# The step projection of a state-space layer, cut into four 32-row matmuls on two row groups of TensorE

## The chip, the cores and the metric

One core of one Trainium2 chip runs the whole program. The metric is the time of one execution on the device in microseconds; lower is better.

## What is computed

The reference runs two state-space (Mamba-like) layers over one sequence of 4096 tokens with 256 features, adds the input and normalises, then runs a mixture of eight experts and normalises again. All of it is float32. What the change touches is the step size `delta` in each layer's block:

```
dbc   = einsum('ble,re->blr', xb, xp_w)            # 512 channels -> 16 + 16 + 16 rows
delta = dbc[..., :16];  Bm = dbc[..., 16:32];  Cm = dbc[..., 32:]
delta = softplus(einsum('blr,er->ble', delta, dtw) + dtb)     # 16 -> 512 channels
dA    = exp(delta[..., None] * -exp(a_log))
v = 0.6 * v + delta * Bm * xb;   h = dA * h + v;   y = sum_n h * Cm
```

The "step projection" is the second product: 16 inner rows, 512 output channels, for every token.

## The kernel before

`build_mamba` runs the two layers and `build_experts` the rest; the change touches only the first, and the arrays that `kernel` lays out for it. The sequence is cut into 16 chunks of 256 tokens (`TC`), so there are 32 chunks over the two layers. The 512 inner channels are four tiles of 128. Within a chunk the scan is worked in 16 units (`NU`: four channel tiles by four blocks of 64 tokens). For each unit TensorE makes the input of the scan (`v_unit`, L755, two float32 matmuls of 512 columns into one of two buffers `pv`), VectorE runs the scan over it (`scan_unit`, L939 to L950), and GpSimd multiplies with C (`times_c`, L1047) and starts accumulating DMAs over the states (L1055, L1066, L1078). ScalarE computes the decays `da` (`exps`, L552) and all copies out of PSUM.

The order of the work is written by hand. Each engine has a list `items` of pairs (unit after which it runs, function); the list of TensorE holds, at unit 5, first `out_proj(0)` of an older chunk and then `dt_proj` of the next chunk, and so the step projection stands between `v_unit` of unit 5 and that of unit 6. Everything is done in order on an engine; engines meet at semaphores.

All products that go through the PSUM buffers `pp0` and `pp1` (one bank each, 128 partitions by 2 by 256 float32) are numbered as jobs (`job_xp`, `job_dt`, `job_u` and so on). Job n uses buffer n modulo 2, `ring` makes TensorE wait until ScalarE has read job n-2 (`proj_read`), and each job increments `proj_done` once when it is there. The step projection is two jobs: job i makes channel tiles 2i and 2i+1.

The way to the step projection: `x_proj` (L696) multiplies the 512 channels with `w_xp`, laid out for 96 output rows (`DBC`): rows 0 to 15 hold delta, 32 to 47 B (`B_ROW`), 64 to 79 C (`C_ROW`), the others zero. `dbc_copy` (L503, ScalarE) copies the 96 rows to `dbc`. Then `dt_proj` (L706) multiplies all 96 rows of `dbc` with all 96 rows of `w_dt`, of which only rows 0 to 15 are not zero. `softplus_in` (L517, L518, then L521 and L523) reads the result on ScalarE, `softplus_sum`, `correction` and `step_size` go on on VectorE (L876, L881, L889). `b_transpose` (L716) turns the 96 rows of `dbc` for `moving`, and `store_c` (L288) writes the C rows to `c_rows` in HBM, from where `load_c` (L301) spreads them over all partitions into `cb` for GpSimd.

Other matmuls that the text names: L642 (`x_transpose`), L650 (`project`), L676 (`conv`), L731 and L736 (`u_block`: four transposes into partitions 0 to 63 of a `pp` buffer, then a product of 16 stationary columns into its partitions 64 to 79), L770 (`skip_term`), L780 (`n_sum`), L799 (`out_proj`). A float32 matmul of the code shows as two instructions in the trace, each with a weight load of its own; so `dt_proj` has 8 of each per chunk.

Of the kernel before, what the change touches and what calls it, by code (L numbers as in the profile page):

```python
# [27 lines left out]
P = 128  # L28
# [5 lines left out]
N = 16  # L34
R = 16
# [11 lines left out]
HN = 8  # L47
NU = ET * NB
DBC = 96
B_ROW, C_ROW = 32, 64  # L50
U_FLOOR = 2.0 ** -80

JOBS = 14
# [57 lines left out]
def job_xp(g):  # L111

    return JOBS * g + 5

def job_dt(g, i):

    return JOBS * g + 6 + i
# [12 lines left out]
def build_mamba(nc, ins, seq):  # L131

    with ExitStack() as ctx:
        def sb(name, shape, dt=F32):
            return ctx.enter_context(nc.sbuf_tensor(name, shape, dt))

        def ps(name, shape, dt=F32):
            return ctx.enter_context(nc.psum_tensor(name, shape, dt))
# [10 lines left out]
        w_dt = sb("w_dt", [DBC, E])  # L149
# [23 lines left out]
        dbc = sb("dbc", [DBC, TC])  # L173
# [15 lines left out]
        pp = [ps(f"pp{s}", [P, 2, TC]) for s in range(2)]  # L189
# [437 lines left out]
        def _(pe):  # L627
# [3 lines left out]
            def ring(job, first):  # L631

                if first > 1:
                    pe.wait_ge(s["proj_read"], job - 1)
                return first % 2
# [63 lines left out]

            def dt_proj(g, c):  # L700
                pe.wait_ge(s["proj_read"], job_xp(g) + 1)
                for i in range(2):
                    slot = ring(job_dt(g, i), job_dt(0, i))
                    for e in range(2):
                        m = (2 * i + e) * P
                        mm = pe.matmul(pp[slot][:, e, :], w_dt[:, m:m + P], dbc[:],  # L706
                                       start=True, stop=True)
                    mm.then_inc(s["proj_done"], 1)

            def b_transpose(g, c):  # L710
                pe.wait_ge(s["proj_read"], job_xp(g) + 1)
# [93 lines left out]
            def front(g, c):  # L805
                for f in (x_transpose, x_part(0), x_part(1), conv(0), conv(1), conv(2), conv(3), x_proj, dt_proj,
                          b_transpose):
                    f(g, c)
                pe.wait_ge(s["carry_loaded"], 16 * (2 * NB))
                pe.wait_ge(s["padded"], 2 * NB)  # L810
                for b in range(NB):
                    u_block(b)(g, c)
                for f in (x_transpose, x_part(0), x_part(1), conv(0), conv(1), conv(2)):
                    f(g + 1, 1)
# [8 lines left out]
                     (4, "front", x_proj),  # L823
                     (5, "late", out_proj(0)),
                     (5, "front", dt_proj),
                     (6, "late", out_proj(1)),
                     (7, "pre", x_transpose),
# [844 lines left out]
```

## Time and profile before

| | us |
|---|---|
| three runs | 2676.28, 2679.20, 2680.70 |
| median | 2679.2 |
| the profiled execution, its own time | 2682.56 |
| the profiled execution, span from first to last instruction | 2680.7 |
| step projections, first to last start | 34.2 to 2089.6 |
| TensorE busy in the span | 2350.0 (88%) |
| VectorE, ScalarE, GpSimd busy | 1976.2, 1668.4, 1920.8 |
| mean granted TensorE clock | 0.936 |

Span and own time differ by what lies before the first and after the last instruction, 1.9 us. Busy shares are means over a first part (the layers, up to about 2125 us) and a second (the experts), which have different limits. In rows of the trace, "PE" is a matmul and "PEld" a weight load of TensorE, DVE is VectorE, ACT ScalarE, POOL GpSimd, SP SyncE; "96\*128" behind a matmul's names is the stationary operand, rows by columns. A matmul's recorded duration includes about 0.16 us in which its results still run out while the next one already streams, so costs are read from start to start and not from durations.

### The profile page before, as it was taken

To read this page: it belongs to the slowest core of one execution; us is meant where nothing else is said; L and a number is where in the kernel's file an instruction comes from. 1 tells how busy PE (TensorE), PEld (TensorE's weight loads), DVE (VectorE), ACT (ScalarE), POOL (GpSimd) and SP (SyncE) were. 2 spreads that over 40 slices of the span, in tenths; PEclk is the share of its full clock that TensorE was granted. 3 is DMA by queue.
4 is the path that set the end of the run, shared out by engine and by line. 5 is a ranking of instruction groups with operands and counts; after the bars stand their busy time and mean duration, and the time that the engine had idled before them with its cause. 6 is when DMAs were issued, how large, how long until landed. Compare 5 with 4: busy or idle time off the path is not lost. (4 is left out here: it accounts for less than half of the span.)

```text
span 2680.7 us, 31133 instructions
## 1 busy us (share of the span) xinstructions
PE 2350.0 (88%) x8292; PEld 1423.0 (53%) x8292; DVE 1976.2 (74%) x3026; ACT 1668.4 (62%) x3830; POOL 1920.8 (72%) x1045
## 2 busy tenths in 40 slices
PE   5999999999999999999999999999999866239994
PEld 3555555555555555555555555555555435226662
DVE  1788888888888888888888888888888863662212
ACT  5777777777777777777777777777777624012223
POOL 1788888888888888888887887888888870036762
PEclk8999999999999999999999999999999985569997
DMA  6588888888888889888888888888888885314455
GB/s 170 99 156 155 153 154 153 154 155 155 151 154 154 152 154 169 164 153 164 155 154 155 153 154 153 154 155 155 152 154 153 151 133 200 102 32 93 97 102 148
DMA packets 294696, 390.04 MB, mean 145 GB/s; under 512 B 16864, under 2 KB 206560, under 8 KB 294560
## 3 DMA queue, kind: packets, MB, share of 16 engines
q0 software_dynamic: 215760, 257.98, 62.6%
q1 hardware_dynamic: 77280, 130.65, 15.0%
q8 instruction: 33, 0.54, 0.1%
q10 hardware_dynamic: 1584, 0.54, 0.1%
q14 instruction: 39, 0.32, 0.0%
HBM read 124.36 MB, written 34.08 MB: 59 GB/s over the span
## 5 line engine op out<-in xcount | busy, mean ns | idle before, releaser
L1047 POOL TENSOR_TENSOR da<-da,cb 128x1024 f32<-128x1024 f32 x512 | 1371.8, 2679 | 339.5 <-DVE first L950 215.1
L945 DVE TENSOR_TENSOR_SCAN da<-da,pv 128x512 f32<-128x512 f32 x1024 | 1193.9, 1207 | 17.7
L755 PE MATMUL pv<-mv,ut 128*128 128x512 f32 x2048 | 1017.4, 619 | 107.1 <-DVE da L945 107.1
L552 ACT ACTIVATE da<-dl,rate 128x256 f32<-128x256 f32 x2048 | 845.5, 496 | 60.9 <-PE pY L780 58.4
L755 PEld LDWEIGHTS pv<-mv,ut 128*128 128x128 f32 x2048 | 374.7, 193 | 499.9 <-issue 242.6
L939 DVE TENSOR_TENSOR pv<-pv,first 128x16 f32<-128x16 f32 x512 | 90.1, 176 | 274.5 <-PE pv L755 266.1
L650 PEld LDWEIGHTS pp<-xnT,w_in 128*128 128x128 f32 x1024 | 205.6, 201 | 96.6 <-issue 68.9
L650 PE MATMUL pp<-xnT,w_in 128*128 128x256 f32 x1024 | 253.2, 392 | 4.0 <-ACT xnT L445 4.0
L676 PE MATMUL pp<-tmp,wdiag 128*128 128x256 f32 x1024 | 239.5, 381 | 0.0
L676 PEld LDWEIGHTS pp<-tmp,wdiag 128*128 128x128 f32 x1024 | 191.4, 189 | 76.9 <-issue 54.4
L1078 POOL DMA_DIRECT2D da<-da x128 | 214.5, 1676 | 24.7 <-DMA da<-da 24.2
L1055 POOL DMA_DIRECT2D da<-da x128 | 166.1, 1298 | 83.9 <-POOL da L1047 82.8
L1586 POOL DMA_INDIRECT x2s<-x_table,token x64 | 71.3, 1115 | 176.6 <-DVE gate L1535 157.4
L478 ACT ACTIVATE tmp<-pp,prm 128x256 f32<-128x256 f32 x128 | 53.5, 470 | 187.8 <-PE pp L676 187.8
L1066 POOL DMA_DIRECT2D da<-da x128 | 165.2, 1290 | 6.7 <-DMA da<-da 6.4
L1597 POOL DMA_INDIRECT x_total<-x2s,token x64 | 111.0, 1735 | 79.5 <-DVE x2s L1547 62.5
L780 PE MATMUL pY<-da,ident 128*128 128x256 f32 x512 | 135.6, 388 | 26.3 <-DMA da<-da 26.3
L912 DVE TENSOR_TENSOR mv<-tri,pD 64x1024 f32<-64x1024 f32 x128 | 153.9, 1204 | 0.3 <-issue 0.2
L1270 ACT ACTIVATE xeT<-pX 128x512 f32<-128x512 f32 x32 | 17.6, 595 | 213.0 <-PE pX L1354 213.0
L537 ACT ACTIVATE ut<-pp 80x512 f32<-80x512 f32 (+1 forms) x128 | 75.8, 592 | 104.6 <-PE pp L736 103.7
L736 PE MATMUL pp<-ut,mv 128*16 128x512 f32 x252 | 132.6, 608 | 0.1
L1547 DVE TENSOR_SCALAR x2s<-pY,gate 128x256 f32<-128x256 f32 x64 | 28.0, 479 | 133.2 <-PE pY L1383 133.2
(152 smaller groups left out, 2754.3 us busy)
## 6 DMA issues: line engine op xcount, KB each, us to landing
da<-da POOLq DMA_DIRECT2D x128, 1024.0 KB, 8.4
cb<-c_rows SPq DMA_DIRECT2D x128, 512.0 KB, 6.0
da<-da POOLq DMA_DIRECT2D x128, 512.0 KB, 6.0
da<-da POOLq DMA_DIRECT2D x128, 256.0 KB, 6.8
xo<-seq SPq DMA_DIRECT2D x32, 256.0 KB, 4.6
seq<-xo SPq DMA_DIRECT2D x32, 256.0 KB, 2.2
w<-in_w SPq DMA_DIRECT2D x16, 512.0 KB, 5.3
x_in<-seq SPq DMA_DIRECT2D x31, 256.0 KB, 2.7
```

Of the source, the lines that this page charges most:

```text
L552: ins_ = act.activation(da[et][:, :, n, :], dl[q][:, et, :].rearrange("p (b t) -> p b t", b=NB), ACT.Exp, scale=rate[c // NC][:, et, n:n + 1])
L650: mm = pe.matmul(pp[slot][:, e, :], w_in[:, k, m:m + P], xnT[q][:, k, :], start=(k == 0), stop=(k == DK - 1))
L676: mm = pe.matmul(pp[slot][:, e, :], wdiag[:, et, k, :], xb[:, et, k:k + TC], start=(k == 0), stop=(k == TAPS - 1))
L736: mm = pe.matmul(flat[slot][BT:BT + N, :], mv[from_q][from_b][:, :, BT - 1], ut[from_q][from_b][:], start=True, stop=True)
L755: mm = pe.matmul(pv[u % 2][:, h * HN:(h + 1) * HN, :], ut[q][b][:, et * P:(et + 1) * P], mv[q][b][:, h * HN:(h + 1) * HN, :], start=True, ...
L780: mm = pe.matmul(pY[:, 0:TC], ident[:], da[et][:, :, n, :], start=False, stop=(n == LEFT - 1))
L912: dve.tensor_tensor(mv[q][b][0:BT, :, :], tri[:].rearrange("p (o t) -> p o t", o=1).broadcast_to([BT, N, BT]), bT.rearrange("p (n o) -> p ...
L945: dve.tensor_tensor_scan(a[:, to], a[:, to], v[:, to], 0.0, ALU.mult, ALU.add).then_inc(s["scan_done"], 1)
L1047: pool.tensor_tensor(h, h, cb[:, b, :], ALU.mult).then_inc(s["p_done"], 1)
L1055: pool.dma_start(to[:, :, 0:N // 2, :], to[:, :, N // 2:N, :], accum_op=ALU.add).then_inc(s["halves_added"], 16)
L1066: pool.dma_start(da[et][:, :, 0:N // 4, :], da[et][:, :, N // 4:N // 2, :], accum_op=ALU.add).then_inc(s["quarters_added"], 16)
L1078: pool.dma_start(da[et][:, :, 0:N // 8, :], da[et][:, :, N // 8:N // 4, :], accum_op=ALU.add).then_inc(s["eighths_added"], 16)
```

## The change

The C rows move to 80 to 95, and rows 64 to 79 now hold a second copy of delta; for this `w_xp` has the delta weights twice, and `w_dt` has its 16 rows at 0 and again at 64. The two jobs of the step projection are made from different rows: job 0 (buffer `pp0`) from rows 0 to 31, job 1 (`pp1`) from rows 64 to 95. Rows 16 to 31 and 80 to 95 of `w_dt` are zero, so the C rows, which lie in the second group, add nothing. The four matmuls are issued alternately, one of each job, so that neighbours lie on different rows and in different banks. The numbers of columns (128 stationary, 256 moving) and of instructions stay.

```diff
-B_ROW, C_ROW = 32, 64
+B_ROW, DT_ROW, C_ROW = 32, 64, 80
+ROWS = 32
...
             def dt_proj(g, c):
                 pe.wait_ge(s["proj_read"], job_xp(g) + 1)
-                for i in range(2):
-                    slot = ring(job_dt(g, i), job_dt(0, i))
-                    for e in range(2):
-                        m = (2 * i + e) * P
-                        mm = pe.matmul(pp[slot][:, e, :], w_dt[:, m:m + P], dbc[:],
+                slots_ = [ring(job_dt(g, i), job_dt(0, i)) for i in range(2)]
+                for e in range(2):
+                    for i in range(2):
+                        m, r = (2 * i + e) * P, i * DT_ROW
+                        mm = pe.matmul(pp[slots_[i]][:, e, :], w_dt[r:r + ROWS, m:m + P], dbc[r:r + ROWS, :],
                                        start=True, stop=True)
-                    mm.then_inc(s["proj_done"], 1)
+                        if e == 1:
+                            mm.then_inc(s["proj_done"], 1)
...
-    for to, part in ((0, 0), (B_ROW, R), (C_ROW, R + N)):
+    for to, part in ((0, 0), (B_ROW, R), (DT_ROW, 0), (C_ROW, R + N)):
         w_xp[:, :, to:to + N] = x_proj[:, :, part:part + N]
     w_dt = np.zeros((NL, DBC, E), np.float32)
-    w_dt[:, 0:R, :] = a["L0_attn_dt_w"].transpose(0, 2, 1)
+    for r in (0, DT_ROW):
+        w_dt[:, r:r + R, :] = a["L0_attn_dt_w"].transpose(0, 2, 1)
```

On TensorE, in the main part of the first chunk, between the units' matmuls into `pv1` (unit 5) and `pv0` (unit 6), the order before is:

```order
L755 MATMUL pv1<-mv01,ut01 128x512 [waits s_scan_done] x2
L706 MATMUL pp0<-dbc,w_dt 128x256 [waits s_proj_read]
L706 MATMUL pp0<-dbc,w_dt 128x256
L706 MATMUL pp1<-dbc,w_dt 128x256 [waits s_proj_read]
L706 MATMUL pp1<-dbc,w_dt 128x256
L755 MATMUL pv0<-mv02,ut02 128x512 [waits s_scan_done] x2
```

and of the change:

```order
L757 MATMUL pv1<-mv01,ut01 128x512 [waits s_scan_done] x2
L707 MATMUL pp0<-dbc,w_dt 128x256 [waits s_proj_read]
L707 MATMUL pp1<-dbc,w_dt 128x256
L707 MATMUL pp0<-dbc,w_dt 128x256
L707 MATMUL pp1<-dbc,w_dt 128x256
L757 MATMUL pv0<-mv02,ut02 128x512 [waits s_scan_done] x2
```

The neighbours on both sides are the same; inside, the banks alternate, the second wait for `proj_read` is merged into the first, and the first job is complete after the third matmul instead of after the second.

## Rows read from the trace of the kernel before

**Rows 1.** The page's busy times, and TensorE in 40 equal slices of the span.

```profile
PE 2350.0 (88%) x8292; PEld 1423.0 (53%) x8292; DVE 1976.2 (74%) x3026; ACT 1668.4 (62%) x3830; POOL 1920.8 (72%) x1045
...
PE   5999999999999999999999999999999866239994
```

**Rows 2.** Groups of matmuls, whole span: names, shape, count | busy us, mean ns | idle before.

```profile
L755 PE MATMUL pv<-mv,ut 128*128 128x512 f32 x2048 | 1017.4, 619 | 107.1 <-DVE da L945 107.1
...
L736 PE MATMUL pp<-ut,mv 128*16 128x512 f32 x252 | 132.6, 608 | 0.1
...
L706 PE MATMUL pp<-dbc,w_dt 96*128 96x256 f32 x256 | 62.4, 387 | 0.5 <-ACT dbc L503 0.5
```

**Rows 3.** The longest waits, whole span: us in total, times, longest.

```profile
DVE pv L939 <- PE pv L755: 266.1, 162, 14.7
...
PE pv L755 <- DVE da L945: 107.1, 77, 3.9
```

**Rows 4.** Timeline of TensorE in one chunk: start us, length us, [idle before].

```profile
884.96 1.89 PE L799 MATMUL pD<-w_out,y 128*128 128x256 f32 x8
886.68 1.89 PE L706 MATMUL pp<-dbc,w_dt 96*128 96x256 f32 x8
888.41 1.88 PE L755 MATMUL pv<-mv,ut 128*128 128x512 f32 x4
890.13 1.89 PE L799 MATMUL pD<-w_out,y 128*128 128x256 f32 x8
...
898.02 2.24 PE L755 MATMUL pv<-mv,ut 128*128 128x512 f32 x4 [0.83 <-DVE da L945]
...
902.93 3.40 PE L755 MATMUL pv<-mv,ut 128*128 128x512 f32 x4 [2.34 <-DVE da L945]
```

**Rows 5.** Timeline of VectorE, same chunk.

```profile
890.33 0.18 DVE L939 TENSOR_TENSOR pv<-pv,first 128x16 f32<-128x16 f32 x1 [2.40 <-PE pv L755]
...
893.62 3.00 DVE L876 TENSOR_TENSOR dl<-dl,tmp 128x1024 f32<-128x1024 f32 x1
...
900.11 0.17 DVE L927 TENSOR_TENSOR first<-a,hlast 128x16 f32<-128x16 f32 x1 [1.03 <-ACT da L559]
```

**Rows 6.** Timeline of ScalarE, same chunk.

```profile
888.36 0.45 ACT L517 ACTIVATE tmp<-pp,prm 128x256 f32<-128x256 f32 x1
...
896.65 1.06 ACT L528 ACTIVATE tmp<-tmp 128x1024 f32<-128x1024 f32 x1 [1.45 <-DVE dl L876]
```

**Rows 7.** Queue of SyncE, same chunk: the C rows stored, then loaded for all partitions.

```profile
884.00 0.32 SPq L288 DMA_DIRECT2D c_rows<-dbc  x1
...
922.89 11.42 SPq L301 DMA_DIRECT2D cb<-c_rows  x4
```

**Rows 8.** Timeline of TensorE: transposes, and the product with 16 stationary columns.

```profile
893.58 0.60 PE L642 MATMUL pp<-ident,x_in 128*128 128x128 f32 x4
894.01 1.88 PE L755 MATMUL pv<-mv,ut 128*128 128x512 f32 x4
...
919.86 0.60 PE L731 MATMUL pp<-ident,tmp 128*64 128x128 f32 x4
920.39 1.04 PE L736 MATMUL pp<-ut,mv 128*16 128x512 f32 x2
921.36 1.98 PE L755 MATMUL pv<-mv,ut 128*128 128x512 f32 x4
923.18 0.60 PE L731 MATMUL pp<-ident,tmp 128*64 128x128 f32 x4
```

**Rows 9.** Weight loads of the L755 in rows 8.

```profile
921.36 0.30 PEld L755 LDWEIGHTS pv<-mv,ut 128*128 128x128 f32 x2 [0.84 <-issue]
921.90 0.19 PEld L755 LDWEIGHTS pv<-mv,ut 128*128 128x128 f32 x1 [0.24 <-issue]
922.33 0.19 PEld L755 LDWEIGHTS pv<-mv,ut 128*128 128x128 f32 x1 [0.24 <-issue]
```

**Rows 10.** Windows between step projections: us, busy (count) by engine, PEclk, DMA share, GB/s.

```profile
886.70:953.50 66.80, 63.31 (x218) 37.44 (x217) 56.06 (x82) 48.29 (x113) 54.09 (x29) 0.97 0.87 153
...
1020.80:1087.50 66.70, 62.82 (x218) 36.68 (x218) 55.98 (x84) 52.79 (x130) 54.22 (x29) 1.00 0.89 161
```

## The prediction

> **What bounds the kernel now.** I read the busy times first: TensorE is the busiest engine, nine tenths or more in all but a few slices of the first four fifths of the span [rows 1]. That alone proves nothing, so I read who waits for whom. VectorE waits for the matmuls L755 266.1 us in total, and TensorE waits for VectorE's scan 107.1 us in total [rows 3]. So neither is the bound all the time. The timelines of one chunk show when each is. TensorE runs without a gap into and out of the step projection: L799 at 884.96, L706 at 886.68, L755 at 888.41, L799 at 890.13, each beginning 1.72 or 1.73 us after the one before [rows 4]. VectorE meanwhile has stood 2.40 us until the L755 behind the step projection was done, and starts at 890.33 [rows 5]. Only later does TensorE wait for the scan, 0.83 and 2.34 us [rows 4]. So there is one loop: a stretch in which TensorE decides, ending with the L755 of unit 6, then one in which VectorE decides, then TensorE again. The step projection is in the first, on the path. Whatever it loses or gains moves unit 6's scan, and with it the rest of the chunk. The period is 66.8 us [rows 10], and there are 256 / 8 = 32 step projections [rows 2]; **each 0.1 us per chunk is 3.2 us in the total**.
>
> **Does a shift survive the VectorE stretch?** Its length is set by VectorE's scans and by two cross waits: ScalarE waits 1.45 us for VectorE's L876 [rows 6], and VectorE then 1.03 us for ScalarE's L559 [rows 5]. Both hang on L876, which is behind unit 6's scan on VectorE. A later scan moves them all. An earlier one moves them too, as ScalarE has 1.45 us of slack there. So a shift of some tenths either way passes on whole.
>
> **The change part by part.**
>
> The weight load decides between. In the trace a load begins when the matmul before it begins, and never one earlier: after the switch in [rows 9], two loads together take 0.30 us with 0.19 us each, so the second starts 0.11 us after the first, and the third starts at 921.90, when the second matmul does. If it stays so, B1's load begins only when A2 begins streaming, B1 follows 0.11 us later and overlaps A2 by the half. The starts are then A1 0, A2 0.216, B1 0.326, B2 0.542, A3 0.652, A4 0.868, B3 0.978, B4 1.194, the end 1.41 us: five steps and three loads. This lies between the bounds, and is the value that I take, because it adds nothing to what the rows show but the overlap itself.
>
> Going into and out of the small tile. The nearest row is L736, 16 columns at partitions 64 to 79, columns and not rows. The four transposes before it take 919.86 to 920.39, 0.53 us [rows 8]; the four of L642 with as many columns take 893.58 to 894.01, 0.43 us: 0.10 us lost at the entry. L736's two instructions take 920.39 to 921.36, 0.97 us, where two of L755 with as many columns take half of 1.72 us, 0.86 us [rows 4]: 0.11 us at the exit, of which about 0.02 us is L736's own short load. And the first L755 behind it cannot have its weights loaded ahead: its first step is 921.90 - 921.36 = 0.54 us against 0.43 us for the next [rows 9], 0.11 us more, so that the four take 1.82 us and not 1.72 us [rows 8]. I take the same for the step projection, with a full load of 128 columns at the entry too: 0.10 + 0.11 in, 0.09 + 0.11 out, **0.41 us per chunk**. The Trainium skill ("TensorEngine Tiling (Array Packing)", Key Properties) says that changing the tiling mode drains TensorE, and that going to another tile of the same mode does not; L736 agrees with the first half. Its bounds are 0 (a row group might need no such stop) and 0.41 us once; a stop at each change of rows is a rival below.
>
> Sum for a chunk: 0.41 + 1.41 - 1.73 = **+0.09 us**, times 32 = +2.9 us.
>
> The rest costs nothing, together. The product L696 had 96 columns and keeps them. The C rows leave from other partitions, but are stored at 884.00 and first needed by the loads at 922.89 [rows 7], 39 us later; without that cover the whole way of the C rows through HBM would show. The merged wait was long met: L706 idles 0.5 us in the whole span [rows 2]. The first job is complete after six of eight instructions instead of four. ScalarE wants it at 888.36 [rows 6], TensorE starts at 886.68: by my starts A4 ends at 0.21 + 0.87 + 0.21 + 0.16 = 1.45 us, 888.13 (the last 0.16 us is the run-out, 1.89 - 1.73 us in [rows 4]). That is cover of 0.2 us, and if it is gone ScalarE's 1.45 us of slack takes it. Nothing is queued anew on SP or POOL.
>
> The granted clock adds noise. After the wait of 2.34 us four L755 take 3.40 us against 1.88 [rows 4], and that window has a granted clock of 0.97 against 1.00 in one with a period 0.1 us shorter [rows 10]: part of the work ran at 1.2 and not 2.4 GHz after TensorE had stood. If a change falls otherwise over the chunks, up to 0.1 x 32, about 3 us, can move either way.
>
> On the profiled execution's own time this gives 2682.56 + 2.9 = 2685.5 us. It lies 3.4 us above the median of 2679.2 us; on the median the forecast is **2682 us**.
>
> **The rivals.** A measurement of this kernel can tell about 0.2%, 5.4 us, from no change; that is 0.17 us per chunk.
>
> *Full overlap, faster.* If B1's load is done before A2 starts, the stretch is 1.08 us: 0.41 + 1.08 - 1.73 = -0.24 us, -7.7 us, 2671.5 us. For it: row groups 0 and 2 hold nothing else, and B's weights have a place free. Against it: the order of loads in [rows 9]. The Trainium skill ("TensorE: Matmul & The Clock Gate", Part 3, The mechanism) states that TensorE pulls weight loads ahead of matmuls in flight where the row groups do not conflict, and that such matmuls start about 4 ns apart; by that rule the time would be this one. No row here shows two row groups.
>
> *No stop for row groups, faster.* If in and out are free, it is 1.41 - 1.73 = -0.32 us, -10.2 us, 2669 us; with full overlap too, -0.65 us, -20.8 us, 2658 us. For it: the transposes L731 have 64 stationary columns and are entered without loss (L755 at 921.36 needs 1.82 us, all told by its own first load). Against it: L736.
>
> *No overlap, slower.* The pairs run one after the other, because the array or the reads do not let float32 streams of two row groups go together, and only the stops remain: +0.41 us per chunk at the step projection, +13.1 us, 2692 us. It decides if the overlap gives back under 0.24 us of the 0.41. For it: nothing in this trace ever overlaps two matmuls' streams. Against it: the rows are disjoint and so are the banks. This is also the case in which the change does not do what it says.
>
> *A stop at each change of rows, slower.* Three more of 0.10 + 0.11: +1.04 us, +33 us, 2712 us. For it: L736 also lies beside, not on, the columns of L731. Against it: no row.
>
> **How the numbers follow.** Half overlap 0.33, full overlap 0.22, no stop 0.18 (0.07 of it with full overlap), no overlap 0.15, a stop each time 0.10, other 0.02. The likeliest gives the time, 2682 us, its own range 2677 to 2687 by the clock. The range for 8 in 10 leaves out the stop each time and most of the case at 2658: 2667 to 2693. Within 0.2%: 0.25 of the likeliest, 0.06 of full overlap and a little of the others, 0.32. Faster: no stop 0.17, most of full overlap 0.17, the rest 0.03: 0.37. Slower: 0.31.
>
> **What would show it.** In the timeline of TensorE: from the start of the step projection to the start of L757, plus what the L799 before it and the L757 behind it lose, in all 1.8 us by the forecast, 1.5 by full overlap, 2.1 by none, 2.8 by a stop each time, 1.4 or 1.1 with no stop. Starts of B's matmuls recorded right behind those of A would show overlap; a load of B before A2's start would show the pull-ahead. The stop shows as a first step of L757 of 0.54 us. The period must move from 66.8 us by the same amount; if it does not, the claim that the shift passes on is wrong, and VectorE's 2.40 us ahead of unit 6 would have swallowed it. The forecast is wrong if the stretch is outside 1.65 to 1.98 us.

## The result, and the profile after

The change is faster: 2665.78 us median of five runs (2662.04 to 2668.87) against 2679.51 us of the kernel before in the same comparison, -13.7 us, a ratio of 0.9949 with a 95% interval of 0.9935 to 0.9964. That is below the stated range of 2667 to 2693 us, and on the other side of the forecast, which had 2682 us. The interval in microseconds is -9.6 to -17.4. The profiled execution has a span of 2662.5 us, 18.2 us under that of before; it is one execution, and the medians say 13.7.

The page of the kernel after, its busy times; and the group of the step projection, by shape (columns as in [rows 2]):

```profile
PE 2335.0 (88%) x8292; PEld 1393.8 (52%) x8292; DVE 1978.9 (74%) x3026; ACT 1668.9 (63%) x3830; POOL 1920.6 (72%) x1045
```

```profile
L707 PE MATMUL pp<-dbc,w_dt 32*128 32x256 f32 x256 | 37.2, 408 | 0.6 <-ACT dbc L504 0.6
```

As many matmuls as before, but their busy time (in which two at once count once) fell from 62.4 [rows 2] to 37.2 us, while the mean of one rose. That is overlap. The waits over the whole span, to be read beside [rows 3]:

```profile
DVE pv L941 <- PE pv L757: 249.0, 162, 14.7
...
PE pv L757 <- DVE da L947: 105.6, 77, 3.7
```

VectorE waits 17.1 us less for TensorE, and TensorE waits for VectorE about as long as before (105.6 us, was 107.1): the time came out of the stretch in which TensorE decides.

The timeline of TensorE through the same chunk as [rows 4]:

```profile
878.96 1.89 PE L801 MATMUL pD<-w_out,y 128*128 128x256 f32 x8
880.78 1.13 PE L707 MATMUL pp<-dbc,w_dt 32*128 32x256 f32 x8
881.84 1.98 PE L757 MATMUL pv<-mv,ut 128*128 128x512 f32 x4
883.66 1.89 PE L801 MATMUL pD<-w_out,y 128*128 128x256 f32 x8
```

From L801 to the next L801 it is 4.70 us, and was 5.17 us. It splits into L801 to L707, 1.82 us where it was 1.72 (+0.10, the stop going in); L707 to L757, 1.06 us where it was 1.73; and L757 to L801, 1.82 us where it was 1.72 (+0.10, a weight load that is not hidden). With the prediction's sizes for the other load (0.11) and the stop going out (0.09), the 1.06 us leave **0.86 us of streaming: four steps of 0.216 us for the eight matmul instructions** (experiments 1 and 4 give the same without these sizes). In all -0.47 us a chunk.

How eight become four shows in two narrow windows. First the matmul instructions of the step projection that begin within 0.05 us of 880.78 (0.48 us covers both, and is longer than usual because they wait for their loads), then the weight loads within 0.03 us, then all loads from there to the next unit's:

```profile
880.78 0.48 PE L707 MATMUL pp<-dbc,w_dt 32*128 32x256 f32 x2
```

```profile
880.78 0.19 PEld L707 LDWEIGHTS pp<-dbc,w_dt 32*128 32x128 f32 x2 [0.33 <-issue]
```

```profile
880.78 0.73 PEld L707 LDWEIGHTS pp<-dbc,w_dt 32*128 32x128 f32 x8 [0.33 <-issue]
881.84 0.30 PEld L757 LDWEIGHTS pv<-mv,ut 128*128 128x128 f32 x2 [0.33 <-DVE da L947]
882.38 0.19 PEld L757 LDWEIGHTS pv<-mv,ut 128*128 128x128 f32 x1 [0.24 <-issue]
```

Two matmuls begin together, and two loads run together: 0.19 us for both, where two on the full array took 0.30 us one after the other [rows 9]. By the code the second matmul instruction is A2, on the same rows as A1. Where all eight instructions lie on the same rows, only one begins in such a window (experiment 1), so the one that began here with A1 is not A2 but B1. It went past A2.

VectorE's wait ahead of unit 6's scan shrank from 2.40 us [rows 5] to 1.94 us, by what TensorE gained:

```profile
883.86 0.18 DVE L941 TENSOR_TENSOR pv<-pv,first 128x16 f32<-128x16 f32 x1 [1.94 <-PE pv L757]
...
887.15 3.01 DVE L878 TENSOR_TENSOR dl<-dl,tmp 128x1024 f32<-128x1024 f32 x1
...
893.65 0.17 DVE L929 TENSOR_TENSOR first<-a,hlast 128x16 f32<-128x16 f32 x1 [1.03 <-ACT da L560]
```

L878 and the wait for L560 stand as long after it as before: 883.86 to 893.65 is 9.79 us, 890.33 to 900.11 was 9.78 us [rows 5]. And the window from one step projection to the next, to be read beside [rows 10]:

```profile
880.80:947.10 66.30, 63.09 (x217) 36.88 (x216) 56.02 (x82) 48.27 (x114) 53.93 (x29) 0.97 0.86 154
```

66.3 us against 66.8 us, at the same granted clock of 0.97. Over all chunks, the first and the last weight load of the step projection are at:

```profile
L707 PEld LDWEIGHTS pp<-dbc,w_dt x256: 181/185/333, 32.4 to 2074.4; 32*128 32x128 f32 x128
```

That is 2042.0 us where the kernel before took 2055.4 us (34.2 to 2089.6). About 1 us of the difference is the last step projection's own shortening; the rest is 0.4 us for each of the 31 periods between. So nearly all of the 0.47 us passed on.

### The profile page after: what moved, and what is told of

It is laid out like the page before. It is cut to its first block and busy times, and to the rows that moved or that the text cites. A ratio compares the mean times of both kernels' runs of the same rounds, so it can differ in the third digit from the quotient of the medians.

```text
span 2662.5 us, 31157 instructions
## 1 busy us (share of the span) xinstructions
PE 2335.0 (88%) x8292; PEld 1393.8 (52%) x8292; DVE 1978.9 (74%) x3026; ACT 1668.9 (63%) x3830; POOL 1920.6 (72%) x1045
## 5 line engine op out<-in xcount | busy, mean ns | idle before, releaser
L757 PE MATMUL pv<-mv,ut 128*128 128x512 f32 x2048 | 1021.7, 621 | 105.6 <-DVE da L947 105.6
L757 PEld LDWEIGHTS pv<-mv,ut 128*128 128x128 f32 x2048 | 372.6, 193 | 506.9 <-issue 245.7
L914 DVE TENSOR_TENSOR mv<-tri,pD 64x1024 f32<-64x1024 f32 x128 | 153.9, 1204 | 0.3 <-issue 0.2
```

The lines of the kernel that those rows point to most:

```text
L757: mm = pe.matmul(pv[u % 2][:, h * HN:(h + 1) * HN, :], ut[q][b][:, et * P:(et + 1) * P], mv[q][b][:, h * HN:(h + 1) * HN, :], start=True, ...
L914: dve.tensor_tensor(mv[q][b][0:BT, :, :], tri[:].rearrange("p (o t) -> p o t", o=1).broadcast_to([BT, N, BT]), bT.rearrange("p (n o) -> p ...
```

## The experiments

**1. Without the second row group.** All four matmuls on rows 0 to 31:

```diff
-                        m, r = (2 * i + e) * P, i * DT_ROW
+                        m, r = (2 * i + e) * P, 0
```

> The edit puts all four matmuls of the step projection on rows 0 to 31, still 32 rows each and still alternating between the two banks. Theory (two row groups stream side by side; going into and out of the small tile costs about 0.41 us): without the second group the eight instructions need 8 x 0.216 = 1.73 us again and the stop remains, so the step projection takes 0.41 us more per chunk than before the change, 32 x 0.41 = 13 us: about 2692 us, ratio 1.005 to the kernel before, and 27 us slower than the change. Rival (fewer rows alone make a matmul or its weight load cheaper, or the alternating banks do): as fast as the change, 2666 us, ratio 0.995.

Measured: 2691.97 us, ratio 1.0046 (1.0034 to 1.0059), +12.4 us against before. Timeline of TensorE:

```profile
886.49 1.89 PE L801 MATMUL pD<-w_out,y 128*128 128x256 f32 x8
888.31 1.99 PE L707 MATMUL pp<-dbc,w_dt 32*128 32x256 f32 x8
890.23 1.98 PE L757 MATMUL pv<-mv,ut 128*128 128x512 f32 x4
```

L707 to L757 takes 1.92 us: 1.73 + 0.11 + 0.09, eight steps again. That is 0.86 us more than in the change, four steps of 0.216 us. With 1.82 us from L801 to L707 the stop and the loads stand as in the change. And in the narrow window at 888.3 only one matmul instruction of the step projection begins:

```profile
888.31 0.48 PE L707 MATMUL pp<-dbc,w_dt 32*128 32x256 f32 x1
```

So a visit to the small tile costs 0.4 us; 32 times 0.39 to 0.41 is 12.5 to 13.1 us, and 12.4 us were measured. Nothing but the second group wins anything: 26.2 us lie between this kernel and the change.

**2. The order inside.** Two row groups, but both matmuls of the first ahead of both of the second:

```diff
-                for e in range(2):
-                    for i in range(2):
+                for i in range(2):
+                    for e in range(2):
                         m, r = (2 * i + e) * P, i * DT_ROW
```

> The edit keeps the two row groups and issues the four matmuls in the order of the kernel before: both of rows 0 to 31, then both of rows 64 to 95. Theory (each row group takes its instructions from a queue of its own, whatever stands between them for the other): the second group starts with the first, four steps of 0.21 us, 2666 us, ratio 0.995. Rival 1 (only neighbours in program order go side by side): of the eight instructions only one pair overlaps, 7 steps, 1.51 us plus 0.41 us, +0.19 us per chunk, 2686 us, ratio 1.002. Rival 2 (the second group may pass two instructions but not four): between the two.

Measured: 2664.41 us, ratio 0.9944 (0.9932 to 0.9956), the same as the change. The step projection, and the matmul instructions in it that begin within 0.12 us of 881.70:

```profile
881.79 1.14 PE L707 MATMUL pp<-dbc,w_dt 32*128 32x256 f32 x8
882.86 1.98 PE L757 MATMUL pv<-mv,ut 128*128 128x512 f32 x4
```

```profile
881.79 0.49 PE L707 MATMUL pp<-dbc,w_dt 32*128 32x256 f32 x2
```

Here all four instructions of rows 0 to 31 stand ahead of the first of rows 64 to 95, and the two groups still begin together. So it is not a matter of neighbours: the second group does not stand in line behind the first, past four matmul instructions and their loads. The alternation of the change wins nothing.

**3. Layout and order alone.** The new rows of `dbc`, the alternating banks and the merged wait, but matmuls of all 96 rows:

```diff
-                        mm = pe.matmul(pp[slots_[i]][:, e, :], w_dt[r:r + ROWS, m:m + P], dbc[r:r + ROWS, :],
+                        mm = pe.matmul(pp[slots_[i]][:, e, :], w_dt[:, m:m + P], dbc[:],
...
-    for r in (0, DT_ROW):
+    for r in (0,):
```

> The edit keeps the new layout of the 96 rows (second copy of delta, C at row 80) and the alternating order and banks, but each matmul is made from all 96 rows again (only rows 0 to 15 of its weights are not zero). Theory (all of the gain is two row groups side by side, layout, order and merged wait cost nothing): the step projection takes 1.73 us as before the change, no stop, 2679.5 us, ratio 1.000. Rival (a part of the gain is from the order, the merged wait or the later first job): below 2676 us.

Measured: 2680.97 us, ratio 1.0007 (0.9998 to 1.0016). No change within about 4 us: what the prediction costed at nothing costs nothing that this can tell.

**4. Two visits.** One matmul of each group ahead of `out_proj(0)`, one of each behind it:

```diff
+                     (5, "front", dt_first),
                      (5, "late", out_proj(0)),
-                     (5, "front", dt_proj),
+                     (5, "front", dt_second),
```

> The edit takes the change's four matmuls apart: the first of each row group ahead of the output projection of an older chunk, the second of each behind it, so that TensorE enters and leaves the small tile twice per chunk. The number of instructions is the same. Theory (a visit to the small tile costs 0.09 + 0.10 us going in and as much going out, whatever runs in it): +0.4 us per chunk against the change, +13 us: 2679 us, ratio 1.000. Rival (the stop is hidden or is paid only once because the weights of the next matmul wait ready): 2666 us, ratio 0.995.

Measured: 2678.5 us, ratio 0.9994 (0.9986 to 1.0003), 12.7 us above the change. Timeline of TensorE (the added lines shift the numbers: L708, L768 and L812 are L707, L757 and L801 of the change):

```profile
884.74 0.70 PE L708 MATMUL pp<-dbc,w_dt 32*128 32x256 f32 x4
885.37 1.99 PE L812 MATMUL pD<-w_out,y 128*128 128x256 f32 x8
887.29 0.70 PE L708 MATMUL pp<-dbc,w_dt 32*128 32x256 f32 x4
887.92 1.12 PE L768 MATMUL pv<-mv,ut 128*128 128x512 f32 x2
```

Each visit of four matmul instructions takes 0.63 us, two steps of 0.216 and 0.20 us of load and stop; the one visit of eight took 1.06 us, two steps more. The L812 between the visits takes 1.92 us instead of 1.72. The toll is for the visit and is the same for four instructions as for eight; here the second toll eats the whole gain.

**5 to 7. The other small tile, with a strided stream.** L736 pays such a toll four times a chunk, 0.31 us each [rows 8], 126 times in all. If its product makes 80 columns for partitions 0 to 79, the full tile serves, and the transposes write over the first 64 partitions afterwards. For one access pattern to take all 80 columns I stored the rows of `mv` with the state innermost. The fifth kernel is this on top of the change, the sixth the same on the kernel before, the seventh the layout of `mv` alone on top of the change:

```diff
-        mv = [[sb(f"mv{q}{b}", [KV, N, BT]) for b in range(NB)] for q in range(2)]
+        mv = [[sb(f"mv{q}{b}", [KV, BT, N]) for b in range(NB)] for q in range(2)]
...
-                        mm = pe.matmul(flat[slot][BT:BT + N, :], mv[from_q][from_b][:, :, BT - 1],
-                                       ut[from_q][from_b][:], start=True, stop=True)
+                        pe.matmul(flat[slot][0:BT + N, :],
+                                  mv[from_q][from_b][:, BT - 5:BT, :].rearrange("p t n -> p (t n)"),
+                                  ut[from_q][from_b][:], start=True, stop=True)
...
-                                   mv[q][b][:, h * HN:(h + 1) * HN, :], start=True, stop=True)
+                                   mv[q][b][:, :, h * HN:(h + 1) * HN].rearrange("p t n -> p n t"), start=True, stop=True)
```

> On top of the change, the other small tile of the kernel goes: the product L736 of the kernel before (16 stationary columns into partitions 64 to 79, four times a chunk) becomes a product of 80 columns into partitions 0 to 79, made ahead of the four transposes, which then write over partitions 0 to 63. For this the rows of mv are stored with the state innermost, so that the matmuls into pv and VectorE's L912 address it with a stride. Theory (a visit to a small tile costs a stop in and out, 0.10 + 0.11 + 0.10 us measured for this one, four times a chunk, 126 in all): 39 us of TensorE's time go. They lie where VectorE is nearly gapless, so a part is lost to waits for it; from a third to all of it comes through: 2626 to 2653 us, ratio 0.980 to 0.990. Rival (the stride slows the matmuls or VectorE, or VectorE decides there alone): 2664 us or more, ratio 0.994 or above.

> The same edit on the kernel before, whose step projection is on 96 rows. Theory (stops of the two places add up and each is paid where TensorE decides): as much under the kernel before as the other kernel is under the change, 14 us slower than that one, 2640 to 2667 us. Rival (the step projection's gain depends on what TensorE does later in the chunk): the difference of the two is well under 14 us.

> On top of the change, only the layout of mv with the state innermost; the product of 16 columns stays behind the transposes. Theory (the stops are what the edit without them wins, the stride is free on TensorE and VectorE): as the change, 2666 us, ratio 0.995. Rival (the stride costs or wins something): another time, and other steps than 0.43 us of the matmuls into pv or other than 1.20 us of L912 in the trace.

Measured: 3283.04, 3296.19 and 3317.47 us, ratios 1.2258, 1.2308 and 1.2384. All three miss what I expected by over 600 us. The kernel with the layout alone shows why; matmuls into `pv` in its timeline, then VectorE's L914 (L912 of the kernel before), which writes `mv`:

```profile
902.04 3.59 PE L757 MATMUL pv<-mv,ut 128*128 128x512 f32 x4
905.46 0.62 PE L733 MATMUL pp<-ident,tmp 128*64 128x128 f32 x4
```

```profile
904.83 1.92 DVE L914 TENSOR_TENSOR mv<-tri,pD 64x1024 f32<-64x1024 f32 x1
```

The four matmul instructions take 3.42 us from start to start where they took 1.72: here a moving operand read with a step of 64 bytes streams at half the speed. VectorE's L914, which writes with that step, takes 1.92 us and not 1.20. The differences among the three are as the theory has them all the same: 34.4 us from the product's new place (3317.47 - 3283.04), of the 39 us that 126 stops were put at, and 13.2 us from the step projection (3296.19 - 3283.04), the change's own gain over again in a kernel whose TensorE takes far longer.

**8. The same without the stride.** ScalarE makes the 16 columns of all four blocks in one operation into a small tensor with 64 columns ahead of them:

```diff
+            def last_column(g, c):
+                act.wait_ge(s["bT_done"], g + 1)
+                act.activation(last[c % 2][0:BT, BT:].rearrange("p (b n) -> p b n", b=NB),
+                               pD[0:BT, 0:NB * DBC].rearrange("p (b r) -> p b r", b=NB)[:, :, B_ROW:B_ROW + N],
+                               ACT.Copy, scale=tri[:, BT - 1:BT]).then_inc(s["last_done"], 1)
...
-                    else:
-                        pe.wait_ge(s["moving_done"], NB * g + b)
+                    elif b == 1:
+                        pe.wait_ge(s["last_done"], g + 1)
...
+                        pe.matmul(flat[slot][0:BT + N, :], last[from_q][:, from_b * N:from_b * N + BT + N],
+                                  ut[from_q][from_b][:], start=True, stop=True)
                     for e in range(ET):
                         mm = pe.transpose(flat[slot][0:BT, e * P:(e + 1) * P], t1[:, e, b * BT:(b + 1) * BT],
                                           ident[:])
```

> The same idea without a strided stream. mv keeps its layout. ScalarE makes the 16 stationary columns of all four blocks in one operation straight from PSUM (the last column of tri times the transposed B) into a small tensor with 64 columns ahead of them, so that the product can take 80 columns into partitions 0 to 79 in the full tile, ahead of the transposes. To make room for the small tensors, each row group of w_dt holds only its own half of the channels. Theory (TensorE decides around the places where the stops of L736 go, 0.31 us each): from a third to all of 39 us comes through under the change's 2665.8: 2627 to 2653 us, ratio 0.980 to 0.990; the first matmul into pv behind the transposes takes 0.43 us and not 0.53. Rival 1 (VectorE decides in that part of the chunk): 2660 to 2668 us, ratio 0.994, with longer waits of TensorE for VectorE in return. Rival 2 (the new operation on ScalarE, or the product ahead of the transposes, delays the chain): above 2668 us.

Measured: **2641.66 us, ratio 0.9855 (0.9839 to 0.9872)**, 37.6 us under the kernel before and 24 us under the change. Timeline of TensorE:

```profile
904.73 1.02 PE L746 MATMUL pp<-ut,last 128*80 128x512 f32 x2
905.58 0.60 PE L749 MATMUL pp<-ident,tmp 128*64 128x128 f32 x4
906.02 1.88 PE L768 MATMUL pv<-mv,ut 128*128 128x512 f32 x4
907.74 1.02 PE L746 MATMUL pp<-ut,last 128*80 128x512 f32 x2
```

Product 0.85 us, transposes 0.44, the unit 1.72: 3.01 us, where [rows 8] have 0.53 + 0.97 + 1.82 = 3.32 us. The stops are gone, 0.31 us each. But the edit took away a wait too, that of the transposes for VectorE's L914, and so the gain may be that wait's.

**9 and 10. Which part of it.** The ninth kernel is all of experiment 8 with the product back in its small tile behind the transposes. The tenth is the ninth with the wait for VectorE put back beside the new one:

```diff
-                    elif b == 1:
-                        pe.wait_ge(s["last_done"], g + 1)
+                    else:
+                        pe.wait_ge(s["last_done"], g + 1)
+                        pe.wait_ge(s["moving_done"], NB * g + b)
```

> As the kernel e8_u_full, with ScalarE's operation, the small tensors, the halved w_dt and the wait for them in place of the wait for VectorE's L912, but the product of 16 columns stays in its small tile at partitions 64 to 79, behind the transposes. Theory (what e8_u_full wins is the stops): as the change, 2666 us, ratio 0.995. Rival (its gain is from the wait for VectorE that falls away): as e8_u_full.

> As e9_copy_only, with the wait of each block's transposes for VectorE's L912 put back beside the new one. Theory 1 (the 10.7 us that e9_copy_only won over the change are that wait): as the change, 2666 us, ratio 0.995. Theory 2 (they come from the smaller tensors, their place in memory, or the ScalarE operation): as e9_copy_only, 2655 us, ratio 0.9905.

Measured: 2655.04 us, ratio 0.9905 (0.9889 to 0.9922); and 2663.82 us, ratio 0.9947 (0.9933 to 0.9960), the change's own. The ninth lies between its theory and its rival: neither had it alone. The waits of TensorE for VectorE's scan, over the whole span of the ninth and of the eighth:

```profile
PE pv L768 <- DVE da L958: 105.0, 79, 3.7
```

```profile
PE pv L768 <- DVE da L958: 107.0, 79, 3.7
```

Of the 24 us between the eighth kernel and the change, 10.7 us (2665.8 - 2655.0) are there with the product still in its small tile. Of these, putting the wait for L914 back takes 8.8 us (2663.8 - 2655.0), and the rest is within the noise. So they are the wait's, and ScalarE's operation, the small tensors and the halved `w_dt` win nothing that the tenth kernel shows. In the profiles TensorE stands 20.9 us ahead of the transposes in the tenth kernel and 14.4 us in the ninth, 6.5 us of the 8.8.

The other 13.4 us (2655.0 - 2641.7) come with the product's new place. That is a third of the 39 us that the stops cost TensorE. Where the other two thirds went is not shown: if VectorE decided there, TensorE should wait longer for its scan, and it waits 107.0 against 105.0 us. Nor was the product moved ahead of the transposes without the full tile, so that the order has no part in the 13.4 us is argued, not shown.

## Why the prediction was wrong

- *What bounds the kernel, and that a shift passes on whole.* Held, or nearly so. The stretch moved by 0.47 us and the mean period by about 0.4 us, and experiments 1 and 4 moved the total by 12 to 13 us for 0.39 to 0.41 us a chunk.
- *Going into and out of the small tile, 0.41 us.* Held: 0.10 + 0.11 + 0.09 + 0.10 us in the change, +12.4 us in experiment 1. Stop for stop, the tile of 32 rows costs what the tile of 16 columns in [rows 8] did. The Trainium skill ("TensorEngine Tiling (Array Packing)", Key Properties) states that a change of tiling mode drains TensorE and a change of tile alone does not. The trace agrees: one stop in, one out, and none at the changes of rows between.
- *Instructions and columns, and what can overlap.* **This step failed.** I took the eight instructions to begin in the order of the program, with at most A2 beside B1, B2 beside A3, and A4 beside B3, and called five steps, 1.08 us, the least possible. The runs show two row groups that do not wait for each other's instructions: B1 begins with A1. The streaming is four steps, 0.86 us, below the 1.08 us that I had called the least possible. I had bounded the unknown by the array's rows only and kept the program order as a fact, though no row showed two groups and so none could show an order between them. That everything is done in order on an engine, as the description of the kernel has it, does not hold for these instructions.
- *The weight load decides between.* Failed with it. Loads of two groups run side by side, 0.19 us for two. What [rows 9] shows, one load ahead and never two, is of a single group; with it I put three loads of 0.11 us on the path that are not there.
- The sum with what was measured: 0.41 + 0.86 - 1.73 = -0.46 us, times 32 = -14.7 us, against -13.7 us. I had +0.09 us. By the measure that I had set (the step projection and what its neighbours lose) the stretch is 1.06 + 0.10 + 0.10 = 1.26 us, well outside 1.65 to 1.98 us.
- *Full overlap,* the rival with chance 0.22 and -7.7 us, had the sign and the mechanism, but was built on the same order. It allowed five steps and no fewer; four were measured. The Trainium skill ("TensorE: Matmul & The Clock Gate", Part 3, The mechanism) states that loads are pulled ahead where row groups do not conflict and that such matmuls begin almost together. The trace agrees on both: two loads and two matmul instructions at 880.78. What makes it four steps and not five is that B1 also goes past A2, which stands before it in the program; in experiment 2 it goes past four such instructions.
- *No stop for row groups, no overlap, a stop at each change of rows.* Excluded by experiments 1 and 4 and by the timeline.
- *The rest costs nothing,* and the first job's later end: held in experiment 3 within its noise, and no wait of ScalarE for it shows in the chunk.

## What to carry to other kernels

In this kernel float32 matmuls of 32 rows ran in pairs, on two row groups (rows 0 to 31 and 64 to 95) and into two different banks, and both orders of issue gave the same time. Other row groups, more than two of them, and one bank for both were not run. Each visit to a small tile cost TensorE about 0.4 us, so gather the small matmuls into one visit, and count the visits before the matmuls. A small product beside full ones, such as L736, may be better off padded to the full tile: experiment 8 gained by it. Where no row shows how two streams stand to each other, take neither order nor overlap as given, and bound the cost by full overlap of everything that the data allow.

## What the runs showed that I had not expected

- Instructions of one row group begin ahead of four matmul instructions of another group that stand before them in the program (experiment 2).
- Weight loads of two row groups run at the same time: two in 0.19 us, against 0.30 us on the full array.
- A float32 moving operand with a step of 64 bytes streams at half the speed: 0.86 us for 512 columns against 0.43 us (experiment 7). VectorE writes with that step in 1.92 us what took 1.20 us.
